# Perceiver layer with a mixture of experts: another order of the cross-attention, and the expert bias added by matrix multiplications

## The chip, the core and the metric

The kernel runs on one core of a Trainium2 chip. The metric is the device time of one launch, in microseconds (us); lower is better. TensorE is called PE here, VectorE DVE, ScalarE ACT, GpSimd POOL and SyncE SP. PE writes its results to eight banks of an accumulation memory (bank 0 to 7), each 512 float32 values wide on 128 partitions; DVE and ACT copy them from there to on-chip tiles.

## The reference

The input x is 4 sequences of 128 tokens by 128 features, the context 4 by 2048 by 128. Three residual blocks follow each other, and all of it is float32:

```python
x = x + xattn(layernorm(x), ctx)   # 2 heads, causal mask: only the first 128 context rows count
x = x + attn(layernorm(x))         # 16 heads of 8, attention over the 4 sequences at each token
x = x + ffn(layernorm(x))          # 8 experts, 2 chosen for each of 512 tokens
# xattn: softmax(q k^T / 8 + mask) v, then @ Wp.T + bp
# attn:  x @ w_tor.T + b_tor, in_proj with its bias, softmax over 4 keys, @ out_w.T + out_b
# ffn:   out[token] += weight * (gelu(x[token] @ w1[e]) @ w2[e]); return out + bias
```

The `bias` of the last line, 128 values, is what is called the expert bias below.

## The kernel before

It is one straight program with a list of instructions for each engine. An instruction waits until semaphores have reached a count, so the order in which each engine's instructions are written is the order in which they run; nothing is scheduled at run time. S is 4 (the sequences, index t), B and D are 128.

**Loads.** SP issues the context, x, a small tile, the self-attention weights `ws_sb`, then `row_sb` (six rows of biases, copied to all 128 partitions), then eight transfers of the expert weights. The semaphore `rows_in` tells that `row_sb` has landed.

**Cross-attention (about 7 to 18 us).** PE makes keys and queries, then for each t the scores of both heads (`scores(t)`, L708). DVE adds the mask and takes the row maximum (`masked(t)`, L439), ACT the exponential (`both(t)`, L316). PE turns the probabilities (`probs_turned(t)`, L753), ACT copies them (`probs_by_key(t)`, L326), and PE multiplies them by the values (`probs_out(t)`, L764). `values(0)` and `values(1)` (L722, L723) make the projected values of two sequences each, with the bias of the projection from `row_sb` added by a multiplication with an identity; ACT copies the first pair (`values_out(0)`, L321) and DVE the second (L471). The counts of tokens per expert (rank, L741 and L742) and the product of two self-attention weights (`wqkv`, L746, copied by ACT at L343) stand between these on PE. DVE then runs `residual_a(t)` and `residual_b(t)` (L482, L487), the statistics and `norm_apply` (L499) for each t, with a power on POOL (L292) between them, and `slots_taken(t)` (L424) makes the tile `take`, which says which slot of which expert a token gets.

**Self-attention (18 to 37 us).** PE transposes each normalised sequence (L779), adds a bias and projects it (L805, L810); DVE does the products, sums and softmax over four keys (L514 to L578), with one exponential on ACT in two pieces (L370). Meanwhile PE turns the slot tile (L794) for ACT to copy (`turned(k)`, L350). The sum with the residual stays in banks 3 and 4 (`X2_BANK`).

**Experts (37 to 65 us).** PE gathers the normalised tokens by slot (`gather(t)`, L884, L887) with two pairs of idle-filling matmuls (`keep_warm`, L680) between. Each engine then reads a count and branches (L898, L899 on PE): the path taken holds, for each expert e, `hidden(e)` (L911), a gelu on ACT (L385), `expert_out(e)` (L924) and a copy on DVE (`by_feature(e)`, L634). After experts 2, 5 and 7 the results are turned (L931), weighted on DVE (`gated`, L641) and added to banks 3 and 4 (`scatter`, L936). At last DVE adds the expert bias while it copies both halves out of banks 3 and 4 (L654), and SP writes each half to memory (L224).

Of the kernel before, what the change touches and what calls it, by code (L numbers as in the profile page):

```python
# [30 lines left out]
def perceiver_layer(nc, x, xT, ctxT, w_qk, w_vp, w_self, small, rows, w1, w2, out):  # L31
# [21 lines left out]
    RANK_BANK = 4  # L53
# [4 lines left out]
    XO_BANK = [0, 7, 3, 4]  # L58
    WQKV_BANK = 7
    BQKV_BANK = 3  # L60
    XNT1_BANK = [1, 5, 1, 5]
    QKV_BANK = [6, 2, 0, 7]
# [9 lines left out]
    YT_BANK = 7  # L72
# [13 lines left out]
    with ExitStack() as ctx:  # L86
# [103 lines left out]
        nbias_done bias_done centre_zeroed centre_done  # L190
# [3 lines left out]
        gate_done      qkv_done expr_done x2b_done fold_done vp_ps vp_done vp_late  # L194
# [12 lines left out]
        @block.sync  # L207
        def _(sp):
            sp.dma_start(ctx_sb[:], ctxT).then_inc(s["ctx_in"], 16)
            sp.dma_start(x_sb[:], x.rearrange("s b d -> b s d")).then_inc(s["x_in"], 16)  # L210
            sp.dma_start(small_sb[:], small).then_inc(s["small_in"], 16)
            sp.dma_start(ws_sb[:], w_self).then_inc(s["ws_in"], 16)
            sp.dma_start(row_sb[:], rows.rearrange("(o r) d -> o r d", o=1).to_broadcast([128, 6, D])).then_inc(s["rows_in"], 16)
            for p in range(E // 2):
                sp.dma_start(w1_sb[:, 2 * p:2 * p + 2], w1[:, 2 * p:2 * p + 2]).then_inc(w1_in[p], 16)
                sp.dma_start(w2_sb[:, 2 * p:2 * p + 2], w2[:, 2 * p:2 * p + 2]).then_inc(w2_in[p], 16)

            sp.wait_ge(s["most_done"], 1)
            fullest = sp.alloc_register("fullest_for_sp")
            sp.reg_load(fullest, most[0:1, 0:1])  # L220
            with sp.If_lt(fullest, LIMIT + 1):
                for t in (0, 2):
                    sp.wait_ge(s["res_done"], t + 2)
                    sp.dma_start(out[t:t + 2].rearrange("s b d -> b s d"), res[:, t:t + 2]).then_inc(s["out_done"], 16)  # L224
                sp.wait_ge(s["out_done"], 16 * 2)
            with sp.Else():
                for t in range(S):
                    sp.wait_ge(s["acc_done"], S * (E - 1) + t + 1)
                    sp.dma_start(out[t], acc[:, (E - 1) % 2, t]).then_inc(s["out_done"], 16)
                sp.wait_ge(s["out_done"], 16 * S)  # L230
# [68 lines left out]
        def _(act):  # L299
# [37 lines left out]
            both(1)  # L337
            values_out(0)
            probs_by_key(0)
            both(2)  # L340
            probs_by_key(1)
            act.wait_ge(s["wqkv_ps"], 1)
            a.activation(wqkv_sb[:].rearrange("p a d -> p (a d)"), bank[WQKV_BANK][:, 0:3 * D], ACT.Copy).then_inc(s["wqkv_done"], 1)  # L343
            both(3)
            probs_by_key(2)
# [20 lines left out]
            turned(2)  # L366
            for i in range(2):
                act.wait_ge(s["scd_done"], i + 1)
                part = slice(0, 3) if i == 0 else slice(3, S)
                a.activation(expd[:, part].rearrange("p q k h -> p (q k h)"), scd[:, part].rearrange("p q k h -> p (q k h)"), ACT.Exp, scale=QSCALE).then_inc(s["expd_done"], 1)  # L370
# [8 lines left out]
            with act.If_lt(fullest, LIMIT + 1):  # L379
# [12 lines left out]
                for e in range(E):  # L392
                    gelu(e, 0)
                    gelu(e, 1)
            with act.Else():
                for t in range(S):
                    act.wait_ge(s["xnT_ps"], S + t + 1)
                    a.activation(xnT[2][:, t], bank[XNT2_BANK[t]][:, 0:B], ACT.Copy).then_inc(s["xnT_done"], 1)

                for e in range(E):  # L400
                    if e >= 2:
                        act.wait_ge(s["y_ps"], S * (e - 1))
                    for c in range(FC):
                        act.wait_ge(s["h_ps"], FC * e + c + 1)
                        a.activation(hid[:, e % 2, c], bank[H_BANK[c]][:], ACT.Gelu).then_inc(s["h_done"], 1)

        @block.vector
        def _(dve):
# [61 lines left out]
            dve.wait_ge(s["vp_ps"], 2)  # L470
            v.tensor_copy(vp_sb[:, 2:S].rearrange("p s h d -> p (s h d)"), bank[VP_BANK[1]][:]).then_inc(s["vp_late"], 1)  # L471
            slots_taken(1)

# [52 lines left out]
            for w in range(S + 1):  # L526
# [9 lines left out]
                if w == S:  # L536
                    slots_taken(2)
                    slots_taken(3)
                if w:
                    norm_apply(1, x1[:, w - 1], w - 1)  # L540
            products(0, 1, 0, 2)
# [78 lines left out]
            ffn_bias = row_sb[:, 2:3, :].to_broadcast([128, 2, D])  # L620
# [3 lines left out]
            with dve.If_lt(fullest, LIMIT + 1):  # L624
# [7 lines left out]
                def by_feature(e):  # L632
                    dve.wait_ge(s["yT_ps"], e + 1)
                    v.tensor_copy(yT[:, :, e], bank[YT_BANK][:, 0:WIDE].rearrange("p (t n) -> p t n", n=CELL)).then_inc(s["yT_done"], 1)  # L634

# [16 lines left out]
                for t in range(0, S, 2):  # L652
                    dve.wait_ge(s["sum_ps"], t // 2 + 1)
                    v.tensor_tensor(res[:, t:t + 2], bank[X2_BANK[t // 2]][:, 0:2 * D].rearrange("p (t d) -> p t d", d=D), ffn_bias,  # L654
                                    ALU.add).then_inc(s["res_done"], 2)
            with dve.Else():

                for i in range(2):
                    v.tensor_tensor(x2b[:, 2 * i:2 * i + 2], bank[X2_BANK[i]][:, 0:2 * D].rearrange("p (t d) -> p t d", d=D), ffn_bias,
                                    ALU.add).then_inc(s["x2b_done"], 1)  # L660
# [12 lines left out]
        def _(pe):  # L673
# [37 lines left out]
            def values(i):  # L711
# [179 lines left out]

            for t in range(S):
                gather(t)
                if t < S - 2:
                    keep_warm(GATHER_WARM)
            pe.wait_ge(s["most_done"], 1)
            fullest = pe.alloc_register("fullest_for_pe")
            pe.reg_load(fullest, most[0:1, 0:1])  # L898
            with pe.If_lt(fullest, LIMIT + 1):  # L899
# [16 lines left out]
                def expert_out(e):  # L916
                    pe.wait_ge(w2_in[e // 2], 16)
                    pe.wait_ge(s["hr_done"], 2 * (e + 1))
                    if e:
                        pe.wait_ge(s["yT_done"], e)  # L920
                    else:
                        pe.wait_ge(s["xg_act"], 3)
                    for c in range(FC):
                        last = mm(bank[YT_BANK][:, 0:WIDE], w2_sb[:, e, c], hidr[:, e % 2, c], start=(c == 0), stop=(c == FC - 1))  # L924
# [106 lines left out]
```

## Time and profile before

| | us |
|---|---|
| median of 3 runs | 72.47 |
| lowest and highest | 71.53, 72.59 |
| time of the profiled execution | 72.31 |
| span of the profiled execution | 68.4 |
| PE busy | 59.2 (87%) |
| PE weight loads busy | 47.6 (70%) |
| DVE busy | 35.7 (52%) |
| ACT busy | 24.9 (36%) |
| POOL busy | 10.3 (15%) |

The span is what the trace covers; 3.9 us of the execution's time lie outside of it. The granted clock of PE is full in all 40 slices of the span. The share of the chain of work that ended last is PE 62%, DVE 16%, DMA 7%, and small parts for the rest; between 41 and 60 us it is PE alone. The input transfers run until about 20 us, and then only the output's remain. A float32 matmul shows as two records, and records of neighbouring matmuls overlap, since each holds the time until its result is written; the distance between the starts of two instructions is what one takes from PE's throughput.

### The profile page before, as it was taken

How to read it: one execution, taken by the hardware profiler on the slowest of the kernel's cores; microseconds unless marked ns; L12 is line 12 of the kernel's file. 1: busy time of each engine (PE TensorE's matmuls, PEld its weight loads, DVE VectorE, ACT ScalarE, POOL GpSimd, SP SyncE). 2: the span in 40 equal slices, each digit the busy share in tenths (PEclk: the TensorE clock that was granted, in tenths of full speed). 3: DMA queues.
4: the chain of work that ended last, by engine and by line, in shares of the span. 5: the costliest groups of instructions: out<-in, count | busy, mean ns of one | idle time of the engine just before them, and what ended most of it. 6: DMA issues, size and time to landing. Idle time of an engine off the chain costs nothing.

```text
span 68.4 us, 1153 instructions
## 1 busy us (share of the span) xinstructions
PE 59.2 (87%) x374; PEld 47.6 (70%) x374; DVE 35.7 (52%) x132; ACT 24.9 (36%) x65; POOL 10.3 (15%) x42
## 2 busy tenths in 40 slices
PE   5998689989599959999798989999999999969700
PEld 1255637967444629996596559999999999958500
DVE  1006699469999898979987760011123011411620
ACT  0615176598116526220316634542350532400000
POOL 5881640001434000000006600000000000000000
PEclk9999999999999999999999999999999999999999
DMA  0799799999730000000000000000000000000032
GB/s 0 236 345 336 206 316 415 422 415 405 302 113 0 0 0 0 0 0 0 0 0 0 5 0 10 0 0 0 0 0 0 0 0 0 0 10 0 0 89 79
DMA packets 3239, 6.33 MB, mean 93 GB/s; under 512 B 416, under 2 KB 1696, under 8 KB 3232
## 3 DMA queue, kind: packets, MB, share of 16 engines
q1 hardware_dynamic: 2800, 5.71, 23.3%
q10 hardware_dynamic: 432, 0.52, 2.1%
q8 instruction: 4, 0.07, 0.4%
q14 instruction: 3, 0.02, 0.1%
HBM read 5.97 MB, written 0.26 MB: 91 GB/s over the span
## 4 chain that ended last, share of the span: by engine, by line
PE 62%; DVE 16%; DMA 7%; issue 5%; ACT 2%; POOL 2%; SPq 1%; DVEq 0%; POOLq 0%
PE bank L924 14%; PE bank L911 14%; DMA x_sb<-in_x 7%; PE bank L810 4%; PE bank L805 4%; PE bank L936 4%; DVE pv L578 3%; PE bank L884 3%; PE bank L860 3%; PE bank L722 3%; PE bank L794 2%; PE bank L931 2%; PE bank L865 2%; POOL rstd L280 2%; DVE nscore L439 1%
## 5 line engine op out<-in xcount | busy, mean ns | idle before, releaser
L385 ACT ACTIVATE hid<-bank 128x336 f32<-128x336 f32 x16 | 7.2, 451 | 10.8 <-PE bank L911 9.8
L924 PE MATMUL bank<-hid,w_sb 128*128 128x168 f32 x64 | 10.5, 307 | 0.5 <-DVE yT L634 0.5
L911 PE MATMUL bank<-xg,w_sb 128*128 128x168 f32 x64 | 10.3, 307 | 0.3 <-DVE xg L629 0.3
L634 DVE COPY yT<-bank 128x168 f32<-128x168 f32 x8 | 2.7, 333 | 14.8 <-PE bank L924 14.8
L924 PEld LDWEIGHTS bank<-hid,w_sb 128*128 128x128 f32 x64 | 9.4, 190 | 0.7 <-issue 0.7
L911 PEld LDWEIGHTS bank<-xg,w_sb 128*128 128x128 f32 x64 | 9.4, 190 | 0.5 <-issue 0.5
L296 POOL TENSOR_TENSOR rstd<-mv,half 128x1 f32<-128x1 f32 x4 | 2.2, 551 | 15.3 <-DVE mv L495 15.3
L684 PE MATMUL bank<-const-float32-0.0 128*32 128x512 f32 (+1 forms) x6 | 3.7, 769 | 0.8 <-PEq L1024 0.8
L860 PE MATMUL bank<-ident,pv 128*128 128x128 f32 x32 | 4.2, 278 | 0.0
L860 PEld LDWEIGHTS bank<-ident,pv 128*128 128x128 f32 x32 | 3.8, 192 | 0.5 <-DVE pv L578 0.5
L316 ACT ACTIVATE prob<-nscore,nbias,nrstd 128x128 f32<-128x128 f32 x8 | 3.9, 488 | 0.4 <-DVE nbias L443 0.3
L641 DVE TENSOR_TENSOR ys<-bank,slot_gate 126x512 f32<-126x512 f32 (+1 forms) x4 | 2.1, 554 | 3.5 <-PE bank L931 3.5
L292 POOL TENSOR_TENSOR rstd<-mv,half 128x1 f32<-128x1 f32 x4 | 2.4, 592 | 9.3 <-DVE mv L495 9.3
L936 PE MATMUL bank<-ys,takeT 126*128 126x128 f32 (+1 forms) x24 | 3.3, 279 | 0.4 <-DVE ys L641 0.4
L936 PEld LDWEIGHTS bank<-ys,takeT 126*128 126x128 f32 (+1 forms) x24 | 3.0, 191 | 0.7 <-DVE ys L641 0.7
L684 PEld LDWEIGHTS bank<-const-float32-0.0 128*32 128x32 f32 x6 | 0.8, 153 | 3.5 <-issue 3.5
L810 PE MATMUL bank<-wqkv_sb,xnT 128*128 128x384 f32 x8 | 3.3, 488 | 0.0
L415 DVE BATCH_NORM_STATS2 stats<-x_sb 128x6 f32<-128x128 f32 x4 | 0.9, 281 | 4.6 <-DMA x_sb<-in_x 4.6
L805 PE MATMUL bank<-bias_sb,ident 128*128 128x384 f32 x8 | 3.2, 486 | 0.0
L514 DVE TENSOR_TENSOR qk<-qkv 128x256 f32<-128x256 f32 (+2 forms) x6 | 2.9, 508 | 0.3 <-ACT qkv L362 0.3
L578 DVE TENSOR_TENSOR pv<-pn,qkv 128x256 f32<-128x256 f32 x8 | 2.9, 420 | 0.1
L764 PE MATMUL bank<-vp_sb,probT 128*128 128x128 f32 x16 | 2.6, 286 | 0.3 <-ACT wqkv_sb L343 0.3
(122 smaller groups left out, 104.8 us busy)
## 6 DMA issues: line engine op xcount, KB each, us to landing
w_sb<-in_w SPq DMA_DIRECT2D x8, 512.0 KB, 11.4
row_sb<-in_rows SPq DMA_DIRECT2D x1, 384.0 KB, 7.1
ws_sb<-in_w_self SPq DMA_DIRECT2D x1, 320.0 KB, 4.7
ctx_sb<-in_ctxT SPq DMA_DIRECT2D x1, 256.0 KB, 3.1
xT_sb<-in_xT ACTq DMA_DIRECT2D x1, 256.0 KB, 4.3
x_sb<-in_x SPq DMA_DIRECT2D x1, 256.0 KB, 4.5
out<-acc SPq DMA_DIRECT2D x2, 128.0 KB, 2.6
wqk_sb<-in_w_qk ACTq DMA_DIRECT2D x1, 128.0 KB, 3.3
```

Of the source, the lines that this page charges most:

```text
L316: a.activation(prob[:, t, h], nscore[:, t, h], ACT.Exp, bias=nbias[:, t, h:h + 1], scale=nrstd[:, t:t + 1], accum_out=psum_row[:, t, h:h + ...
L385: a.activation(hidr[:, e % 2, 2 * c:2 * c + 2], bank[HR_BANK[e % 2][c]][:, 0:2 * WIDE].rearrange("p (c n) -> p c n", c=2), ACT.Gelu).then_ ...
L514: v.tensor_tensor(out_qk, heads_of(queries), heads_of(keys), ALU.mult).then_inc(s["qk_done"], 1)
L578: v.tensor_tensor(pv[:, q, k0:k1].rearrange("p k (h d) -> p k h d", d=HD), pn[:, q, k0:k1].rearrange("p k (h o) -> p k h o", o=1).to_broad ...
L634: v.tensor_copy(yT[:, :, e], bank[YT_BANK][:, 0:WIDE].rearrange("p (t n) -> p t n", n=CELL)).then_inc(s["yT_done"], 1)
L684: mm(bank[FOLD_BANK[1]][0:32, 0:n], zero[:, 0:32], zero[:, 0:n], start=True, stop=True)
L805: mm(bank[QKV_BANK[t]][:, 0:3 * D], ident[:], bias_sb[:].rearrange("p a d -> p (a d)"), start=True, stop=False)
L810: mm(bank[QKV_BANK[t]][:, 0:3 * D], xnT[1][:, t], wqkv_sb[:].rearrange("p a d -> p (a d)"), start=False, stop=True)\
L860: last = mm(bank[OT_BANK[q]][:, 0:B], pv[:, q, k], ident[:], start=(k == 0), stop=(k == S - 1))
L911: last = mm(bank[HR_BANK[e % 2][c // 2]][:, c % 2 * WIDE:(c % 2 + 1) * WIDE], w1_sb[:, e, c * 128:(c + 1) * 128], xg[:, e].rearrange("p t ...
L924: last = mm(bank[YT_BANK][:, 0:WIDE], w2_sb[:, e, c], hidr[:, e % 2, c], start=(c == 0), stop=(c == FC - 1))
L936: last = mm(bank[X2_BANK[t // 2]][:, t % 2 * D:(t % 2 + 1) * D], takeT[0:width(k), k, t], ys[0:width(k), k % 2, t], start=False, stop=(k = ...
```

## The change

It has five parts. In the cross-attention, PE's order is another: the values of the first pair come right after the rank, ahead of the last scores, and the weight product comes after the first `probs_out`. Several banks are assigned otherwise. ACT copies the second pair of values too, which DVE did, and copies the weight product later. The four `slots_taken` on DVE move: one stays in front of the residuals, two stand before the last `norm_apply`, one after it. ACT's first exponential of the self-attention moves ahead of its last copy of turned slots. The last expert's output goes to bank 1 instead of 7, without its wait for DVE's copy. The expert bias is added to banks 3 and 4 by multiplications with an identity during the gather: the first pair in place of the second pair of idle-filling matmuls, the second pair after the last gather. What remains for the end is a plain copy of each half, the first by DVE and the second by ACT.

```diff
@@ -52,3 +52,3 @@
     QUERY_BANK = [3, 4]
-    RANK_BANK = 4
+    RANK_BANK = 0
     SCORE_BANK = [[5, 6], [1, 2], [5, 6], [1, 2]]
...
@@ -57,7 +57,7 @@
     VP_BANK = [3, 4]
-    XO_BANK = [0, 7, 3, 4]
+    XO_BANK = [0, 3, 5, 4]
     WQKV_BANK = 7
-    BQKV_BANK = 3
-    XNT1_BANK = [1, 5, 1, 5]
-    QKV_BANK = [6, 2, 0, 7]
+    BQKV_BANK = 4
+    XNT1_BANK = [1, 7, 1, 7]
+    QKV_BANK = [6, 2, 0, 3]
     X2_BANK = [3, 4]
...
@@ -71,3 +71,3 @@
     HR_BANK = [[0, 1], [5, 6]]
-    YT_BANK = 7
+    YT_BANK = [7] * 7 + [1]
     YS_BANK = [[2, 2], [2, 2], [2, 0]]
...
@@ -222,3 +222,3 @@
       for t in (0, 2):
-          sp.wait_ge(s["res_done"], t + 2)
+          sp.wait_ge(s["res_late" if t else "res_done"], 1)
           sp.dma_start(out[t:t + 2].rearrange("s b d -> b s d"), res[:, t:t + 2]).then_inc(s["out_done"], 16)
...
@@ -337,10 +337,11 @@
   both(1)
-  values_out(0)
   probs_by_key(0)
+  values_out(0)
   both(2)
   probs_by_key(1)
-  act.wait_ge(s["wqkv_ps"], 1)
-  a.activation(wqkv_sb[:].rearrange("p a d -> p (a d)"), bank[WQKV_BANK][:, 0:3 * D], ACT.Copy).then_inc(s["wqkv_done"], 1)
+  values_out(1)
   both(3)
   probs_by_key(2)
+  act.wait_ge(s["wqkv_ps"], 1)
+  a.activation(wqkv_sb[:].rearrange("p a d -> p (a d)"), bank[WQKV_BANK][:, 0:3 * D], ACT.Copy).then_inc(s["wqkv_done"], 1)
   probs_by_key(3)
...
@@ -365,4 +366,5 @@
   turned(1)
-  turned(2)
   for i in range(2):
+      if i == 1:
+          turned(2)
       act.wait_ge(s["scd_done"], i + 1)
...
@@ -394,2 +396,4 @@
           gelu(e, 1)
+      act.wait_ge(s["sum_ps"], 2)
+      a.activation(res[:, 2:S].rearrange("p t d -> p (t d)"), bank[X2_BANK[1]][:, 0:2 * D], ACT.Copy).then_inc(s["res_late"], 1)
   with act.Else():
...
@@ -469,6 +473,2 @@
   slots_taken(0)
-  dve.wait_ge(s["vp_ps"], 2)
-  v.tensor_copy(vp_sb[:, 2:S].rearrange("p s h d -> p (s h d)"), bank[VP_BANK[1]][:]).then_inc(s["vp_late"], 1)
-  slots_taken(1)
-
 
...
@@ -536,6 +536,7 @@
       if w == S:
+          slots_taken(1)
           slots_taken(2)
-          slots_taken(3)
       if w:
           norm_apply(1, x1[:, w - 1], w - 1)
+  slots_taken(3)
   products(0, 1, 0, 2)
...
@@ -651,6 +651,4 @@
       gated(G - 1, 2, S)
-      for t in range(0, S, 2):
-          dve.wait_ge(s["sum_ps"], t // 2 + 1)
-          v.tensor_tensor(res[:, t:t + 2], bank[X2_BANK[t // 2]][:, 0:2 * D].rearrange("p (t d) -> p t d", d=D), ffn_bias,
-                          ALU.add).then_inc(s["res_done"], 2)
+      dve.wait_ge(s["sum_ps"], 1)
+      v.tensor_copy(res[:, 0:2].rearrange("p t d -> p (t d)"), bank[X2_BANK[0]][:, 0:2 * D]).then_inc(s["res_done"], 1)
   with dve.Else():
...
@@ -715,4 +713,3 @@
       else:
-          pe.wait_ge(s["most_done"], 1)
-          pe.wait_ge(s["code_done"], 1)
+          pe.wait_ge(s["query_done"], 1)
       pe.wait_ge(s["rows_in"], 16)
...
@@ -740,2 +737,3 @@
   pe.wait_ge(s["tri_done"], 1)
+  pe.wait_ge(s["fold_done"], XH)
   mm(bank[RANK_BANK][:, 0:S * E], tri_b[:], picked[:].rearrange("p t e -> p (t e)"), start=True, stop=True)
...
@@ -743,6 +741,2 @@
       .then_inc(s["rank_ps"], 1)
-  scores(3)
-  pe.wait_ge(s["fold_done"], XH)
-  mm(bank[WQKV_BANK][:, 0:3 * D], ws_sb[:, 0], ws_sb[:, 1:4].rearrange("p a d -> p (a d)"), start=True, stop=True).then_inc(s["wqkv_ps"], 1)
-  pe.wait_ge(s["ident_done"], 1)
 
...
@@ -757,7 +751,6 @@
       pe.wait_ge(s["probT_done"], t + 1)
-      pe.wait_ge(s["vp_done"], 1)
-      if t == 1:
-          pe.wait_ge(s["wqkv_done"], 1)
-      elif t >= 2:
-          pe.wait_ge(s["vp_late"], 1)
+      pe.wait_ge(s["vp_done"], t // 2 + 1)
+      if t == 0:
+          pe.wait_ge(s["most_done"], 1)
+          pe.wait_ge(s["code_done"], 1)
       for h in range(XH):
...
@@ -767,2 +760,3 @@
   values(0)
+  scores(3)
   probs_turned(0)
...
@@ -771,2 +765,3 @@
   probs_out(0)
+  mm(bank[WQKV_BANK][:, 0:3 * D], ws_sb[:, 0], ws_sb[:, 1:4].rearrange("p a d -> p (a d)"), start=True, stop=True).then_inc(s["wqkv_ps"], 1)
   probs_turned(2)
...
@@ -778,2 +773,4 @@
       pe.wait_ge(s["xn_done"], t + 1)
+      if t == 1:
+          pe.wait_ge(s["wqkv_done"], 1)
       tr(bank[XNT1_BANK[t]][:, 0:B], xn[1][:, t], ident[:]).then_inc(s["xnT_ps"], 1)
...
@@ -891,6 +888,18 @@
 
+  def ffn_bias(i):
+
+      pe.wait_ge(s["mv_done"], 2 * S + 2 * (i + 1))
+      pe.wait_ge(s["xn_done"], S + 2 * (i + 1))
+      for t in (2 * i, 2 * i + 1):
+          last = mm(bank[X2_BANK[i]][:, t % 2 * D:(t % 2 + 1) * D], ident[:], row_sb[:, 2, :], start=False, stop=True, skip_group_check=True)
+      if i:
+          last.then_inc(s["bias_ps"], 1)
+
   for t in range(S):
       gather(t)
-      if t < S - 2:
+      if t == 1:
+          ffn_bias(0)
+      if t == 0:
           keep_warm(GATHER_WARM)
+  ffn_bias(1)
   pe.wait_ge(s["most_done"], 1)
...
@@ -918,8 +927,8 @@
           pe.wait_ge(s["hr_done"], 2 * (e + 1))
-          if e:
-              pe.wait_ge(s["yT_done"], e)
-          else:
+          if e == 0:
               pe.wait_ge(s["xg_act"], 3)
+          elif YT_BANK[e] == YT_BANK[e - 1]:
+              pe.wait_ge(s["yT_done"], e)
           for c in range(FC):
-              last = mm(bank[YT_BANK][:, 0:WIDE], w2_sb[:, e, c], hidr[:, e % 2, c], start=(c == 0), stop=(c == FC - 1))
+              last = mm(bank[YT_BANK[e]][:, 0:WIDE], w2_sb[:, e, c], hidr[:, e % 2, c], start=(c == 0), stop=(c == FC - 1))
           last.then_inc(s["yT_ps"], 1)
```

The untaken path of the branch gets the same bias from the new multiplications and is changed to match; it does not run here.

**PE in the cross-attention.** The number behind bank is the bank. The rows of before begin with the rank; the two rows with `waits rows_in` begin `values(0)` and `values(1)`, L708 is `scores(3)`, L746 the weight product, L753 a turn of probabilities.

```order
L741 MATMUL bank4<-picked,tri_b 128x32 [waits tri_done,picked_done]
L742 MATMUL bank4<-picked,ones_b 128x32
L708 MATMUL bank1<-keyT,queryT 128x128 [waits score_done,query_done,key_done]
L708 MATMUL bank2<-keyT,queryT 128x128
L746 MATMUL bank7<-ws_sb 128x384 [waits fold_done]
L722 MATMUL bank3<-fold_sb,ctx_sb 128x256 [waits rows_in,bias_done,ident_done,fold_done]
L723 MATMUL bank3<-row_sb,ident 128x128
L722 MATMUL bank3<-fold_sb,ctx_sb 128x256
L723 MATMUL bank3<-row_sb,ident 128x128
L753 MATMUL bank5<-ident,prob 128x128 [waits exp_done,score_done]
L753 MATMUL bank5<-ident,prob 128x128 [waits exp_done]
L722 MATMUL bank4<-fold_sb,ctx_sb 128x256 [waits rows_in,code_done,ident_done,most_done,fold_done]
```

The same place of the change, where L719 and L720 are the values, L706 the scores and L747 the turn:

```order
L739 MATMUL bank0<-picked,tri_b 128x32 [waits fold_done,tri_done,picked_done]
L740 MATMUL bank0<-picked,ones_b 128x32
L719 MATMUL bank3<-fold_sb,ctx_sb 128x256 [waits rows_in,ident_done,query_done,fold_done]
L720 MATMUL bank3<-row_sb,ident 128x128
L719 MATMUL bank3<-fold_sb,ctx_sb 128x256
L720 MATMUL bank3<-row_sb,ident 128x128
L706 MATMUL bank1<-keyT,queryT 128x128 [waits score_done,query_done,key_done]
L706 MATMUL bank2<-keyT,queryT 128x128
L747 MATMUL bank5<-ident,prob 128x128 [waits exp_done,score_done]
L747 MATMUL bank5<-ident,prob 128x128 [waits exp_done]
L719 MATMUL bank4<-fold_sb,ctx_sb 128x256 [waits rows_in,ident_done,bias_done,fold_done]
L720 MATMUL bank4<-row_sb,ident 128x128
```

`values(0)` has come ahead of `scores(3)`, it waits for the queries instead of `bias_done`, the weight product is gone from this stretch, and the rank is in bank 0.

**ACT in the cross-attention.** Of before, from the first exponentials (L316) to the last copy of turned probabilities (L326):

```order
L316 ACTIVATE prob,psum_row<-nscore,nbias,nrstd 128x128 [waits nbias_done,nrstd_done] x4
L321 ACTIVATE vp_sb<-bank3 128x512 [waits vp_ps]
L326 ACTIVATE probT<-bank5 128x256 [waits probT_ps]
L316 ACTIVATE prob,psum_row<-nscore,nbias,nrstd 128x128 [waits nbias_done,nrstd_done] x2
L326 ACTIVATE probT<-bank6 128x256 [waits probT_ps]
L343 ACTIVATE wqkv_sb<-bank7 128x384 [waits wqkv_ps]
L316 ACTIVATE prob,psum_row<-nscore,nbias,nrstd 128x128 [waits nbias_done,nrstd_done] x2
L326 ACTIVATE probT<-bank1 128x256 [waits probT_ps]
L326 ACTIVATE probT<-bank2 128x256 [waits probT_ps]
```

The same place of the change:

```order
L316 ACTIVATE prob,psum_row<-nscore,nbias,nrstd 128x128 [waits nbias_done,nrstd_done] x4
L326 ACTIVATE probT<-bank5 128x256 [waits probT_ps]
L321 ACTIVATE vp_sb<-bank3 128x512 [waits vp_ps]
L316 ACTIVATE prob,psum_row<-nscore,nbias,nrstd 128x128 [waits nbias_done,nrstd_done] x2
L326 ACTIVATE probT<-bank6 128x256 [waits probT_ps]
L321 ACTIVATE vp_sb<-bank4 128x512 [waits vp_ps]
L316 ACTIVATE prob,psum_row<-nscore,nbias,nrstd 128x128 [waits nbias_done,nrstd_done] x2
L326 ACTIVATE probT<-bank1 128x256 [waits probT_ps]
L346 ACTIVATE wqkv_sb<-bank7 128x384 [waits wqkv_ps]
L326 ACTIVATE probT<-bank2 128x256 [waits probT_ps]
```

ACT has one more copy of 512 columns (L321 from bank 4), copies the first turned probabilities before the first values, and copies the weight product (L343, now L346) after the last exponentials.

**PE from the first gather to the branch.** Of before:

```order
L884 MATMUL bank0<-take,xn2 128x336 [waits xn_done,turn_done]
L680 MATMUL bank2<-warm 128x512 x2
L884 MATMUL bank1<-take,xn2 128x336 [waits xn_done]
L680 MATMUL bank2<-warm 128x512 x2
L884 MATMUL bank5<-take,xn2 128x336 [waits xn_done]
L884 MATMUL bank6<-take,xn2 128x168 [waits gates_read,xn_done]
L887 MATMUL bank7<-take,xn2 128x168
L898 TENSOR_LOAD most [waits most_done]
L899 COMPARE_AND_BRANCH
```

The same place of the change, where L894 are the bias multiplications and L881 and L884 the gather:

```order
L881 MATMUL bank0<-take,xn2 128x336 [waits xn_done,turn_done]
L678 MATMUL bank2<-warm 128x512 x2
L881 MATMUL bank1<-take,xn2 128x336 [waits xn_done]
L894 MATMUL bank3<-row_sb,ident 128x128 [waits xn_done,mv_done]
L894 MATMUL bank3<-row_sb,ident 128x128
L881 MATMUL bank5<-take,xn2 128x336 [waits xn_done]
L881 MATMUL bank6<-take,xn2 128x168 [waits gates_read,xn_done]
L884 MATMUL bank7<-take,xn2 128x168
L894 MATMUL bank4<-row_sb,ident 128x128 [waits xn_done,mv_done]
L894 MATMUL bank4<-row_sb,ident 128x128
L907 TENSOR_LOAD most [waits most_done]
L908 COMPARE_AND_BRANCH
```

One pair of idle-filling matmuls has gone, and four bias multiplications have come, two of them between the last gather and the register load of the branch.

## Rows read from the trace of the kernel before

**Rows 1.** The chain that ended last, cross-attention: start us, us, what.

```profile
14.24 0.04 DVE vp_sb L471
14.85 0.08 DVE take L424
15.45 0.36 DVE x1a L482
16.67 0.34 DVE x1a L482
```

**Rows 2.** Timeline, PE from 9.4: start us, us, engine, line, tile, count [idle before <-releaser].

```profile
9.54 0.18 PE L742 MATMUL bank<-picked,ones_b 128*128 128x32 bf16 x1
11.20 0.59 PE L722 MATMUL bank<-fold_sb,ctx_sb 128*128 128x256 f32 x2
12.51 0.38 PE L753 MATMUL bank<-ident,prob 128*128 128x128 f32 x2
14.25 0.61 PE L764 MATMUL bank<-vp_sb,probT 128*128 128x128 f32 x4
```

**Rows 3.** Timeline, ACT and DVE in the same stretch.

```profile
12.71 0.60 ACT L321 ACTIVATE vp_sb<-bank 128x512 f32<-128x512 f32 x1 [1.40 <-PE bank L723]
13.20 0.38 ACT L326 ACTIVATE probT<-bank 128x256 f32<-128x256 f32 x1
13.47 0.49 ACT L316 ACTIVATE prob<-nscore,nbias,nrstd 128x128 f32<-128x128 f32 x1
18.07 0.35 DVE L482 SCALAR_TENSOR_TENSOR x1a<-bank,rsum,x_sb 128x128 f32<-128x128 f32 x1
```

**Rows 4.** Timeline of SP's queue; DMA table of the page (KB, us from issue to landing).

```profile
2.73 0.43 SPq L213 DMA_DIRECT2D row_sb<-in_rows  x1
row_sb<-in_rows SPq DMA_DIRECT2D x1, 384.0 KB, 7.1
```

**Rows 5.** Timeline, DVE from 20.8 to 29.9.

```profile
20.82 0.88 DVE L424 TENSOR_TENSOR take<-slot_no,code 128x336 f32<-128x336 bf16 x2
22.40 0.76 DVE L514 TENSOR_TENSOR qk<-qkv 128x256 f32<-128x256 f32 x2 [0.32 <-ACT qkv L362]
27.29 0.36 DVE L562 TENSOR_TENSOR scd<-sc,scm 128x192 f32<-128x192 f32 x1
28.35 0.75 DVE L521 TENSOR_REDUCE sc<-qk 128x64 f32<-128x576 f32 x1
29.45 0.48 DVE L566 TENSOR_REDUCE exps<-expd 128x48 f32<-128x192 f32 x1 [0.35 <-ACT expd L370]
```

**Rows 6.** The chain at 26 and 39.

```profile
26.55 0.22 PE bank L838 x2
39.09 0.43 PE bank L680 x2
```

**Rows 7.** PE's register load: duration ns min/median/max, first to last start; timeline at the gather's end.

```profile
L898 PEldq TENSOR_LOAD <-most x1: 486/486/486, 39.7 to 39.7; - x1
40.12 0.75 DVE L629 COPY xg<-bank 128x336 f32<-128x336 f32 x2 [0.51 <-PE bank L884]
40.97 2.52 PE L911 MATMUL bank<-xg,w_sb 128*128 128x168 f32 x16 [0.32 <-DVE xg L629]
```

**Rows 8.** Timeline, PE in the last experts.

```profile
58.78 1.31 PE L924 MATMUL bank<-hid,w_sb 128*128 128x168 f32 x8
60.60 1.38 PE L924 MATMUL bank<-hid,w_sb 128*128 128x168 f32 x8 [0.52 <-DVE yT L634]
61.81 1.06 PE L936 MATMUL bank<-ys,takeT 126*128 126x128 f32 x8
```

**Rows 9.** Timeline at the end; the output DMAs and PE's branches by line.

```profile
64.52 0.87 DVE L654 TENSOR_TENSOR acc<-bank,row_sb 128x256 f32<-128x256 f32 x2 [0.54 <-PE bank L936]
L224 SPq DMA_DIRECT2D out<-acc x2: 399/656/912, 65.0 to 65.4; - x2
L899 PEldq COMPARE_BRANCH  x2: 92/1692/3292, 40.2 to 64.0; - x2
```

More of the change, by code:

```diff
@@ L189, in perceiver_layer @@
         names = """xT_in wqk_in wvp_in small_in wqc_ps wqc_done key_ps key_done query_ps query_done fold_ps nrstd_done
-        nbias_done bias_done centre_zeroed centre_done
+        nbias_done bias_done bias_ps res_late centre_zeroed centre_done
         owner_zeroed owner_low owner_pad x_in ctx_in ws_in rows_in most_done res_done out_done acc_done
@@ L193, in perceiver_layer @@
         rstd_done idx_done mask_zeroed mask_done slot_done tor_zeroed tor_done pick_done pickw_done
-        gate_done      qkv_done expr_done x2b_done fold_done vp_ps vp_done vp_late
+        gate_done      qkv_done expr_done x2b_done fold_done vp_ps vp_done
         score_done exp_done probT_ps probT_done wqkv_ps wqkv_done bqkv_ps bqkv_done turn_ps turn_done xnT_ps xnT_done
@@ L337, in _ @@
             both(1)
+            probs_by_key(0)
             values_out(0)
-            probs_by_key(0)
             both(2)
             probs_by_key(1)
+            values_out(1)
+            both(3)
+            probs_by_key(2)
             act.wait_ge(s["wqkv_ps"], 1)
             a.activation(wqkv_sb[:].rearrange("p a d -> p (a d)"), bank[WQKV_BANK][:, 0:3 * D], ACT.Copy).then_inc(s["wqkv_done"], 1)
-            both(3)
-            probs_by_key(2)
             probs_by_key(3)
@@ L619, in _ @@
                     norm_apply(2, x2_of(w - 1), w - 1)
-            ffn_bias = row_sb[:, 2:3, :].to_broadcast([128, 2, D])
             dve.wait_ge(s["most_done"], 1)
@@ L633, in by_feature @@
                     dve.wait_ge(s["yT_ps"], e + 1)
-                    v.tensor_copy(yT[:, :, e], bank[YT_BANK][:, 0:WIDE].rearrange("p (t n) -> p t n", n=CELL)).then_inc(s["yT_done"], 1)
+                    v.tensor_copy(yT[:, :, e], bank[YT_BANK[e]][:, 0:WIDE].rearrange("p (t n) -> p t n", n=CELL)).then_inc(s["yT_done"], 1)
                 def gated(k, t0, t1):
@@ L651, in _ @@
                 gated(G - 1, 2, S)
-                for t in range(0, S, 2):
-                    dve.wait_ge(s["sum_ps"], t // 2 + 1)
-                    v.tensor_tensor(res[:, t:t + 2], bank[X2_BANK[t // 2]][:, 0:2 * D].rearrange("p (t d) -> p t d", d=D), ffn_bias,
-                                    ALU.add).then_inc(s["res_done"], 2)
+                dve.wait_ge(s["sum_ps"], 1)
+                v.tensor_copy(res[:, 0:2].rearrange("p t d -> p (t d)"), bank[X2_BANK[0]][:, 0:2 * D]).then_inc(s["res_done"], 1)
             with dve.Else():
                 for i in range(2):
-                    v.tensor_tensor(x2b[:, 2 * i:2 * i + 2], bank[X2_BANK[i]][:, 0:2 * D].rearrange("p (t d) -> p t d", d=D), ffn_bias,
-                                    ALU.add).then_inc(s["x2b_done"], 1)
+                    dve.wait_ge(s["bias_ps"], 1)
+                    v.tensor_copy(x2b[:, 2 * i:2 * i + 2].rearrange("p t d -> p (t d)"), bank[X2_BANK[i]][:, 0:2 * D]).then_inc(s["x2b_done"], 1)
                 dve.wait_ge(s["gate_done"], 1)
@@ L918, in expert_out @@
                     pe.wait_ge(s["hr_done"], 2 * (e + 1))
-                    if e:
+                    if e == 0:
+                        pe.wait_ge(s["xg_act"], 3)
+                    elif YT_BANK[e] == YT_BANK[e - 1]:
                         pe.wait_ge(s["yT_done"], e)
-                    else:
-                        pe.wait_ge(s["xg_act"], 3)
                     for c in range(FC):
-                        last = mm(bank[YT_BANK][:, 0:WIDE], w2_sb[:, e, c], hidr[:, e % 2, c], start=(c == 0), stop=(c == FC - 1))
+                        last = mm(bank[YT_BANK[e]][:, 0:WIDE], w2_sb[:, e, c], hidr[:, e % 2, c], start=(c == 0), stop=(c == FC - 1))
                     last.then_inc(s["yT_ps"], 1)
```

## The prediction

> **What bounds the kernel now.** I read the chain that ended last first, then the timeline at each of its stalls, then the tables of single lines. Where PE runs without a gap only less work helps; where the chain waits, an order can help. The change touches four such waits and adds one piece of work.
>
> In the cross-attention the chain goes through DVE. The second pair of values is copied by DVE at 14.24, `slots_taken(1)` follows at 14.85, and only then comes the first residual, at 15.45 [rows 1]. The result it reads was ready earlier: PE's first `probs_out` started at 14.25 and was done after 0.61, at 14.86 [rows 2]. The second residual starts at 16.67, 1.22 later, because the second `probs_out` had waited for ACT's copy of the weight product. After it DVE sets the pace: the third starts at 18.07, 1.40 later [rows 3]. The next wait is 0.35 of DVE for ACT's first self-attention exponential, which ends at 29.42 [rows 5]. The third is DVE's copy at the end of the gather, which PE awaits for 0.32 [rows 7]. The fourth is PE's wait of 0.52 before the last expert's output [rows 8]. From 41 to 60 the chain is PE alone, and nothing of that changes. At the end DVE copies both halves one after the other and SP writes them [rows 9].
>
> **1. Cross-attention.** The new start is set by a transfer. `values(0)` needs `row_sb`; it was issued at 2.73 and took 7.1, so it is there at 9.83 [rows 4]. Before, `values(0)` ran at 11.20 and found it there. Now PE has finished the rank at about 9.6 (the rank's last record starts at 9.54) [rows 2] and must wait for it; 0.07 for the release gives 9.90. What a step takes of PE: a `values` 1.31 (11.20 to 12.51) [rows 2]; a 128-wide multiplication 0.22 [rows 6], so scores or a `probs_out`, two of them, 0.44, and the weight product, three times as wide, 0.65; a turn 0.22, since 12.51 to 14.25 holds two turns and one `values` [rows 2].
>
> So: `values(0)` 9.90, `scores(3)` 11.21, turn 11.65, `values(1)` 11.87, turn 13.18, `probs_out(0)` 13.40, done 0.61 later at 14.01. DVE's first residual starts at 14.06 instead of 15.45, as its own queue is free: `masked(3)` is released by the scores at 11.7 instead of running at 11.2, and the rank's three short instructions and one `take` follow until 13.4. The copy and the second `take` are gone from there. On PE the weight product follows at 13.84, the next turn at 14.49, `probs_out(1)` at 14.71, done at 15.32. DVE would be ready for it at 14.06 + 1.22 = 15.28. So the second residual starts at 15.37, **1.30 earlier** than 16.67, and from there DVE paces as before: the third at 16.77.
>
> ACT must keep up. It has one more 512-wide copy, 0.49 from start to start (12.71 to 13.20), a copy of turned probabilities 0.27 (13.20 to 13.47), an exponential 0.49 [rows 3]. The first turn is done at 12.03, so 12.05 + 0.27 + 0.49 + 2 x 0.49 = 13.79, when the copy for `probs_out(1)` starts; it ends, with 0.38 [rows 3], at 14.17, before 14.71. The second values' copy ends its share at 14.55, the last two exponentials at 15.53, and then the last turn and `probs_out(2)` are done at about 16.65, 0.12 ahead of the third residual. This is the thinnest margin. The weight product's copy, done by 16.3, is needed at the second transpose, near 18.1.
>
> **2. The slot tiles.** Before the last `norm_apply` stood two `take` (0.88 in all) [rows 5], now stand two again, so this costs nothing: they lie under POOL's power. The third comes behind, some 0.41 of DVE, where DVE had 0.32 of idle before the first products [rows 5]. I take **+0.05**, bounds 0 and +0.10.
>
> **3. The exponential.** The differences it needs are done at 27.65 (27.29 + 0.36), so it no longer waits behind a copy of turned slots. DVE's sum can then start when the sums of products end, at 29.10 (28.35 + 0.75), instead of 29.45 [rows 5]: **-0.35**. What is late next is DVE itself. The copy of turned slots is needed only by the scatter, past 50.
>
> **4. The bias on PE.** The first pair replaces two idle-filling matmuls of 0.43 together by two multiplications of 0.22 [rows 6]: 0. The second pair, 0.44, stands between the last gather and the branch. PE was idle there for 0.32 [rows 7], counted from the end of results. The register load does not come behind them in time: it started at 39.7 and took 0.49, while gather was still running [rows 7], so the branch is over by 40.3 and PE waits for DVE. Bounds: nothing if it fills the idle time, +0.44 if the branch or the pair delays the first expert in full. I take **+0.10**, which is 0.44 less 0.32.
>
> **5. The last expert.** Eight records of one expert's output take 1.14 of PE's pace (the chain has them so, and 58.78 + 1.14 = 59.92 is where the next could have begun); it began at 60.60. The scatter behind it began at 61.81, and without the wait it would at 59.92 + 1.14 = 61.06 [rows 8]: **-0.75**. Cover: the gelu is long done, DVE's last copy would end near 61.6, and the turn that needs it comes at 61.9, behind 0.88 of scatter.
>
> **6. The end.** DVE's two additions of 0.42 run back to back until 65.39; ACT's copy of 256 columns, 0.38 [rows 3], could end at 65.3. But SP issues the second output at 65.4, and its first issue lasts from 65.0 for 0.40 [rows 9], so SP was hardly waiting for data. **-0.02**; the copying in parallel is worth next to nothing.
>
> Sum: -1.30 + 0.05 - 0.35 + 0.10 - 0.75 - 0.02 = -2.27. The profiled execution took 72.31 (span 68.4 and 3.9 around it), and 72.31 - 2.27 = 70.0. It was 0.16 below the median of the runs, 72.47, which would give 70.2; I say **70.0**.
>
> **The rivals.**
> - *The biases land early* (0.10). All but one term of part 1 hangs on 9.83. With `row_sb` there by 9.6, PE gains 0.26 more: 69.7. For it: the landing at 9.83 was never tested by a waiting instruction. The Trainium skill (DMA: Bandwidth & Descriptors, Queues, rings and completion order) says that each DMA engine consumes the descriptors of one queue in ring order; by that rule the weights issued behind `row_sb` should not hold it up, and the time would be this one. Whether they do, no row here tells apart; the landing of 7.1 us speaks against much haste.
> - *Small slips* (0.15). ACT misses its margin of 0.12, or the bias pair costs 0.44: about +0.35, 70.4.
> - *The last expert still waits* (0.05), for something behind DVE's copy: without part 5, 70.8. Against it: the profile names DVE's copy, and the gelu of expert 7 is over a microsecond earlier.
> - *The biases land late* (0.12). Every microsecond that `row_sb` is late now costs one, as `scores(3)` is queued behind it. At 11.0 nothing of part 1 is left: -1.1, 71.2. It shares the transfers' time with the weights, and runs may differ.
> - *The same, decisive* (0.04): slower than before. With the landing beyond 9.83 + 2.3 = 12.1 the loss eats all gains; at 13.8 it is 1.7 over, 74.0. For it there is only that the wait is new; against it, that it needs over 9 us of flight instead of 7.1.
> - *A stall for code* (0.04). PE's two branches take 0.09 and 3.29 us, the long one being the jump over the untaken path at the end, from 64.0 [rows 9]; it ends 1.1 before the span does, and hides. With three more instructions on PE and one on ACT the first branch could meet such a stall: 3.29 less the 0.6 that PE waits there anyway is +2.7, and 72.7. The Trainium skill (Runtime: NRT & Kernel Launch, Instruction fetch mechanics) says that a taken branch to code outside the window already fetched stalls for a fetch. The rows agree for the jump at the end, and for the first branch, which falls through, they show none.
>
> **How the numbers follow.** The forecast has 0.50, the rivals 0.10, 0.15, 0.05, 0.12, 0.04 and 0.04. The range runs from 69.4, below the early landing with some slack, to 71.2, at the late one: about 0.2 is left out. Two per cent of 72.47 is 1.45, about what a measurement of this kernel can tell from no change, and the limit is 71.0. Forecast, early landing, slips and most of the waiting expert are under it: 0.77 faster. The late landing, the code stall and the rest make 0.19 within, the decisive landing 0.04 slower.
>
> **What would show it.** In the changed profile `values(0)` should start near 9.9 after a wait of PE; the first residuals near 14.1, 15.4 and 16.8; the first transpose of normalised tokens near 16.7 instead of 18.01; DVE's sum of exponentials without a wait for ACT; the first expert's matmul 1.5 earlier than 40.97; no idle time of PE before the last expert's output; the end of PE 2.3 earlier; and a second output whose issue follows the first without a pause. Wrong would be: a start of `values(0)` past 10.5, ACT behind PE in the turns, an idle PE after the branch, or a granted clock below full.

## The result

| | before | change |
|---|---|---|
| median, us | 72.41 of 4 runs | 67.96 of 4 runs (67.62 to 68.05) |
| ratio, with its 95% interval | | 0.939 (0.932 to 0.947) |
| profiled execution, us | 72.31 | 67.93 |
| its span, us | 68.4 | 66.1 |
| outside the span, us | 3.9 | 1.8 |

The change is 6% faster, where 3% was forecast. The span is 2.25 us shorter, and the prediction's sum was 2.27. The other 2.1 us come from outside the span, where the prediction had carried 3.9 over as a constant. In all four runs of the change the part outside is 1.8 or 1.9. Of the kernel before, 37 executions were timed beside the experiments, and in 36 of them it is 3.5 to 4.3. An execution that lies 1.5% above the fastest of its kernel counts as slow and is left out of the ratios and their intervals; one of the kernel before, of 207.39 us, is among these.

The head of the page of the change, and its row for the queue q8, which fetches instructions:

```profile
span 66.1 us, 1167 instructions
PE 59.5 (90%) x380; PEld 48.9 (74%) x380; DVE 34.7 (53%) x130; ACT 25.8 (39%) x67; POOL 10.3 (16%) x42
...
PEclk9999999999999999999999999999999999999999
...
q8 instruction: 5, 0.08, 0.6%
```

PE is busy for about as long as before (59.5 against 59.2) in a shorter span; its granted clock is full throughout.

**The cross-attention.** The timeline of the change, the same stretch as [rows 2, 3], with the biases' transfer of [rows 4]:

```profile
9.68 0.67 PE L719 MATMUL bank<-fold_sb,ctx_sb 128*128 128x256 f32 x2
11.16 0.49 PE L706 MATMUL bank<-keyT,queryT 64*128 64x128 f32 x4
13.38 0.61 PE L757 MATMUL bank<-vp_sb,probT 128*128 128x128 f32 x4
14.12 0.35 DVE L482 SCALAR_TENSOR_TENSOR x1a<-bank,rsum,x_sb 128x128 f32<-128x128 f32 x1 [0.54 <-PE bank L757]
15.41 0.35 DVE L482 SCALAR_TENSOR_TENSOR x1a<-bank,rsum,x_sb 128x128 f32<-128x128 f32 x1
16.92 0.35 DVE L482 SCALAR_TENSOR_TENSOR x1a<-bank,rsum,x_sb 128x128 f32<-128x128 f32 x1
...
row_sb<-in_rows SPq DMA_DIRECT2D x1, 384.0 KB, 6.3
```

The three residuals were forecast for 14.06, 15.37 and 16.77. `row_sb` landed after 6.3 us this time, at 9.03, so `values(0)` did not wait for it and began at 9.68. The scores began 1.48 later, not 1.31, and so at 11.16 against 11.21 forecast.

**The slot tiles and the exponential.** The timeline where [rows 5] stood:

```profile
21.27 0.76 DVE L514 TENSOR_TENSOR qk<-qkv 128x256 f32<-128x256 f32 x2
...
27.21 0.75 DVE L521 TENSOR_REDUCE sc<-qk 128x64 f32<-128x576 f32 x1
27.88 0.47 DVE L567 TENSOR_REDUCE exps<-expd 128x48 f32<-128x192 f32 x1
```

The first products come 1.13 earlier than in [rows 5]. The sum of exponentials comes 1.57 earlier, with no idle time named before it.

**The gather.** The timeline, and the register load of PE (ns, start), against [rows 7]:

```profile
38.54 0.75 DVE L629 COPY xg<-bank 128x336 f32<-128x336 f32 x2 [0.52 <-PE bank L881]
38.91 0.61 PE L894 MATMUL bank<-row_sb,ident 128*128 128x128 f32 x4
39.39 2.52 PE L920 MATMUL bank<-xg,w_sb 128*128 128x168 f32 x16
...
L907 PEldq TENSOR_LOAD <-most x1: 482/482/482, 38.3 to 38.3; - x1
```

The second bias pair (38.91) lies under DVE's copy, which ends at 39.29, and the first expert begins 0.10 after that, as it did before. It begins 1.58 earlier than 40.97. The register load is done before the bias pair runs.

**The end.** The timeline, SP's output DMAs and PE's branches, against [rows 8, 9]:

```profile
57.20 2.45 PE L933 MATMUL bank<-hid,w_sb 128*128 128x168 f32 x16
...
61.37 1.16 PE L945 MATMUL bank<-ys,takeT 84*128 84x128 f32 x8 [0.39 <-DVE ys L641]
62.12 0.43 DVE L653 COPY acc<-bank 128x256 f32<-128x256 f32 x1 [0.47 <-PE bank L945]
62.56 0.38 ACT L398 ACTIVATE acc<-bank 128x256 f32<-128x256 f32 x1 [5.09 <-PE bank L945]
...
L224 SPq DMA_DIRECT2D out<-acc x2: 398/827/1256, 62.6 to 63.0; - x2
...
L908 PEldq COMPARE_BRANCH  x2: 92/1829/3566, 38.9 to 61.7; - x2
```

The last scatter of the kernel before, from its timeline:

```profile
63.70 1.16 PE L936 MATMUL bank<-ys,takeT 84*128 84x128 f32 x8 [0.39 <-DVE ys L641]
```

The outputs of the last two experts are one row of 16 records with no wait between. The last scatter starts 2.33 earlier than before. ACT's copy ends at 62.94, 2.45 earlier than DVE's second addition did, but SP's two issues are still 0.4 apart, and the second lasts 1.26 instead of 0.91, so the span gains 2.25.

### The profile page after: what moved, and what is told of

It reads as the page before. It is cut to its first block, busy times and chain, and to the rows that moved or that the text cites. A ratio compares the mean times of both kernels' runs of the same rounds, so it can differ in the third digit from the quotient of the medians.

```text
span 66.1 us, 1167 instructions
## 1 busy us (share of the span) xinstructions
PE 59.5 (90%) x380; PEld 48.9 (74%) x380; DVE 34.7 (53%) x130; ACT 25.8 (39%) x67; POOL 10.3 (16%) x42
## 4 chain that ended last, share of the span: by engine, by line
PE 55%; DVE 25%; DMA 7%; issue 5%; ACT 2%; POOL 1%; SPq 1%; DVEq 0%
PE bank L920 14%; PE bank L933 14%; DMA x_sb<-in_x 7%; PE bank L945 4%; PE bank L881 3%; DVE pv L579 3%; DVE qk L514 3%; PE bank L719 3%; PE bank L857 3%; PE bank L706 2%; DVE sc L521 2%; DVE x L487 2%; DVE x1a L482 2%; PE bank L940 2%; PE bank L862 2%
## 5 line engine op out<-in xcount | busy, mean ns | idle before, releaser
L316 ACT ACTIVATE prob<-nscore,nbias,nrstd 128x128 f32<-128x128 f32 x8 | 3.9, 492 | 0.4 <-DVE nbias L447 0.4
L363 ACT ACTIVATE qkv<-bank 128x384 f32<-128x384 f32 x4 | 2.0, 492 | 1.9 <-PE bank L807 1.9
```

The costliest lines, as they stand in the source:

```text
L316: a.activation(prob[:, t, h], nscore[:, t, h], ACT.Exp, bias=nbias[:, t, h:h + 1], scale=nrstd[:, t:t + 1], accum_out=psum_row[:, t, h:h + ...
```

## The experiments

All of them are told here, twelve kernels in three groups. "Outside" is the time of the profiled execution less its span. The spans are those of the profiled executions too. The number of PE's instructions is that of the built program, each 64 bytes, and counts the untaken path of the branch. Each ratio is taken against executions of the kernel before from the same session, whose medians were 72.49, 72.31 and 72.56 for the three groups.

| kernel | PE instructions | median, us | ratio (95%) | span | outside |
|---|---|---|---|---|---|
| before | 1489 | 72.41 | 1 | 68.4 | 3.9 |
| change | 1505 | 67.96 | 0.939 (0.932 to 0.947) | 66.1 | 1.8 |
| b_pe16 | 1505 | 70.34 | 0.970 (0.966 to 0.975) | 68.3 | 1.8 |
| b_dve4 | 1489 | 72.53 | 1.001 (0.998 to 1.003) | 68.6 | 4.2 |
| a_pe16 | 1489 | 70.48 | 0.973 (0.968 to 0.978) | 66.2 | 4.0 |
| a_dve4 | 1505 | 68.46 | 0.943 (0.937 to 0.949) | 66.5 | 1.8 |
| p_cross | 1491 | 69.15 | 0.959 (0.952 to 0.965) | 67.0 | 1.8 |
| p_last | 1489 | 71.61 | 0.990 (0.986 to 0.994) | 68.2 | 4.0 |
| p_exp | 1489 | 71.90 | 0.992 (0.989 to 0.995) | 68.2 | 4.1 |
| p_bias | 1503 | 70.06 | 0.970 (0.965 to 0.974) | 68.2 | 1.8 |
| b_1491 | 1491 | 70.24 | 0.967 (0.961 to 0.973) | 68.4 | 1.8 |
| a_1617 | 1617 | 68.20 | 0.944 (0.934 to 0.953) | 66.0 | 1.8 |
| a_1745 | 1745 | 70.20 | 0.968 (0.962 to 0.974) | 66.2 | 4.0 |
| a_1747 | 1747 | 68.40 | 0.942 (0.935 to 0.949) | 66.3 | 1.8 |

### Whose code is it?

The change also alters the lengths of the engines' programs: PE from 1489 to 1505 instructions, DVE from 251 to 247, ACT from 153 to 155. Theory P: the length of PE's program sets the time outside the span. Theory D: the length of DVE's does. Theory T: it is how the last copies end. Code that never runs separates them.

b_pe16, the kernel before with eight more matmuls at the end of the untaken path:

```diff
                 expert_out(E - 1)
+                keep_warm(8)
```

> The kernel before, with 8 more idle-filling matmuls at the end of PE's untaken path, so that PE's program has 1505 instructions as in the change instead of 1489; nothing of it runs. Theory P (where the end of PE's program lies in the fetched blocks of code sets the time after the span): span 68.4 as before, time outside it 1.8 instead of 3.9, time 70.3, ratio 0.97. Theory D (the same of DVE's program) and theory T (the time outside the span depends on how the last copies end, not on code): 72.4, ratio 1.00, 3.9 outside.

b_dve4, the kernel before with a shorter untaken path on DVE:

```diff
                     for t in range(S):
+                        if e == E - 1 and t >= 2:
+                            continue
```

> The kernel before, with the last two of 32 accumulations left out of DVE's untaken path, so that DVE's program has 247 instructions as in the change instead of 251. Theory D: span 68.4, 1.8 outside it, time 70.3, ratio 0.97. Theories P and T: 72.4, ratio 1.00, 3.9 outside.

a_pe16, the change with PE's untaken path cut back to the old length:

```diff
-                        for c in range(FC):
+                        for c in range(FC if e < E - 1 else FC - 1):
```

> The change, with 4 of the matmuls of the last expert left out of PE's untaken path, so that PE's program has 1489 instructions as in the kernel before. Theory P: span 66.1, time outside it back to 3.9, time 70.0, ratio to before 0.967. Theories D and T: 68.0, ratio 0.939.

a_dve4, the change with DVE's program at the old length:

```diff
+                for _ in range(4):
+                    v.memset(warm[0:1, 0:1], 0.0)
```

> The change, with 4 one-element memsets added to DVE's untaken path, so that DVE's program has 251 instructions as in the kernel before. Theory D: span 66.1, time outside it back to 3.9, time 70.0, ratio 0.967. Theories P and T: 68.0, ratio 0.939.

Of the three lengths PE's decides, in both directions. The kernel before gets 2.15 us faster by sixteen instructions that never run. The change loses 2.5 us when it is cut back, 2.2 of them outside the span. DVE's length does nothing: its two kernels keep their outside times, in 14 runs together. Theories D and T fall. ACT's length is 153 in b_pe16 and 155 in a_pe16, against their outcome, so it is not ACT's either. The spans stay within 0.4 of the kernels they came from. In all of these kernels the program's length, its end and the place to which PE jumps behind the untaken path move together, so that "length" stands for any of the three.

### What is each part worth?

p_cross is the kernel before with all of the diff in the cross-attention's part; p_last with the bank and the wait of the last expert; p_exp with the moved exponential; p_bias with the bias on PE and the two copies. The four kernels' edits are the hunks of the diff shown, and together they are the change. The parts of p_last and p_exp that change the order:

```diff
-    YT_BANK = 7
+    YT_BANK = [7] * 7 + [1]
...
-                    if e:
+                    if e == 0:
+                        pe.wait_ge(s["xg_act"], 3)
+                    elif YT_BANK[e] == YT_BANK[e - 1]:
                         pe.wait_ge(s["yT_done"], e)
-                    else:
-                        pe.wait_ge(s["xg_act"], 3)
...
```

```diff
-            turned(2)
             for i in range(2):
+                if i == 1:
+                    turned(2)
```

> The kernel before with the cross-attention's new orders alone (PE, ACT, the banks and the four slot tiles); PE's program has 1491 instructions. If the parts of the span add up as in the prediction: first residual near 14.1, span about 1.2 shorter (the trace of the change has the transposes 1.14 earlier), 67.2. The time outside the span stays 3.9 if the limit in PE's program lies between 1491 and 1505, so 71.2; it is 1.8, and the time 69.0, if the limit lies between 1489 and 1491. Rival: the earlier start is eaten by a later wait, span 68.0 or more.

> The kernel before with the last expert's output in bank 1 and without its wait, alone; PE's program keeps 1489 instructions. By the prediction's part 5 the span is 0.75 shorter, 67.6, time outside 3.9, 71.7. Rival: it still waits, or what follows waits instead (the copy for the turn), and the span is shorter by under 0.3.

> The kernel before with ACT's first self-attention exponential ahead of the last copy of turned slots, alone; PE's program keeps 1489 instructions. By part 3 the span is 0.35 shorter, 68.0, and the time 72.1. Rival: PE's or ACT's next step waits in its place, no change.

> The kernel before with the expert bias added on PE and the two halves copied by DVE and ACT, alone; PE's program has 1503 instructions. The prediction costed the span at +0.10 and -0.02, so 68.4. Theory P with a limit at or below 1503: 1.8 outside the span and 70.3, so that this part alone holds the whole unforeseen gain; with a limit at 1504 or 1505: 72.4.

The chain of p_cross, start and us:

```profile
14.00 0.36 DVE x1a L480
15.30 0.36 DVE x1a L480
```

In [rows 1] they stand at 15.45 and 16.67. The span of this profiled execution is 1.4 shorter; the median of the four spans is 67.35 against 68.5 beside them, 1.2 shorter, as was expected. p_cross also fell to the short time outside, with only two instructions more: the limit lies between 1489 and 1491. Of the two times expected for it, 71.2 was for a limit above 1491, and 69.0, for this one, is near the 69.15 measured.

The chain of p_last, start and us:

```profile
41.40 2.52 PE bank L911 x16
...
59.37 2.28 PE bank L924 x16
```

From the first expert to the end of the sixteenth record it is 20.25 (41.40 to 61.65). Before, the same way ended at 61.98 and began at 40.97, 21.01. The difference, 0.76, is part 5 of the prediction. The span of this one execution shows only 0.2 of it, since PE was 0.43 later from `values(0)` on (11.63 against 11.20), where nothing was changed; so the stretch is compared and not the span. The ten runs' median is 0.7 below the runs beside it.

The timeline of p_exp at the exponential:

```profile
27.66 0.36 ACT L371 ACTIVATE expd<-scd 128x192 f32<-128x192 f32 x1 [0.66 <-DVE scd L563]
28.33 0.75 DVE L522 TENSOR_REDUCE sc<-qk 128x64 f32<-128x576 f32 x1
28.55 0.59 ACT L350 ACTIVATE takeT<-bank 84x512 f32<-84x512 f32 x1 [0.54 <-PE bank L795]
29.00 0.47 DVE L567 TENSOR_REDUCE exps<-expd 128x48 f32<-128x192 f32 x1
```

The exponential runs when its input is there, and DVE's sum starts at 29.00 instead of 29.45: 0.45, where 0.35 was forecast. The sum starts 0.08 before the record ahead of it has ended; the prediction had put it at the end.

The timeline of p_bias behind the gather:

```profile
40.48 0.61 PE L896 MATMUL bank<-row_sb,ident 128*128 128x128 f32 x4
40.97 2.23 PE L922 MATMUL bank<-xg,w_sb 128*128 128x168 f32 x14
```

The first expert begins at 40.97, to the hundredth as before. The pair costs nothing. As a step of the computation this part is worth little in the span (68.2 against 68.4), and nearly its whole gain of 2.2 us is that it makes PE's program 14 instructions longer.

### Is it a limit or an edge?

Instructions are fetched in blocks. The 5 transfers on q8, 0.08 MB, are of 16384 bytes each in the trace, 256 instructions of 64 bytes. They are taken to be PE's, as one of them starts 1.0 us after PE's jump over the untaken path in the kernel before (64.99 after 64.0) and 0.9 after it in the change (62.63 after 61.7). If the limit is an edge of such blocks, it must come back 256 instructions further on. The next four kernels have this addition to the untaken path, with 1 in b_1491, the kernel before, and with 56, 120 and 121 in a_1617, a_1745 and a_1747, the change:

```diff
                 expert_out(E - 1)
+                keep_warm(1)
```

> The kernel before with one idle-filling matmul (2 instructions) added at the end of PE's untaken path: 1491 instructions on PE, nothing else changed. Theory P with its limit between 1489 and 1491: span 68.4, 1.8 outside it, 70.2, ratio 0.97. If the cross-attention's new orders made the time outside short in another way: 72.4.

> The change with 112 more instructions in PE's untaken path, 1617 in all. Both forms of theory P (a limit that recurs with every block of 256, or one that is passed once) say 1.8 outside the span and 68.0.

> The change with 240 more instructions in PE's untaken path, 1745 in all, which is 1489 + 256. If the limit is an edge of the 16384-byte blocks (256 instructions of 64 bytes) in which the code is fetched, the time outside is back at 4.0 and the time 70.1. If a program only has to be longer than 1489 or so: 1.8 and 68.0.

> The change with 242 more instructions in PE's untaken path, 1747 in all, 1491 + 256. A recurring edge: 1.8 outside again and 68.0, against 70.1 for 1745. A limit passed once: 68.0 as well, and 1745 the same.

b_1491 holds one matmul more than the kernel before, in a place that is never reached, and is 2.3 us faster. a_1745 has the long time outside and a_1747 the short one, 256 instructions above 1489 and 1491, and a_1617, between them, has the short one. So it is not a limit that is passed once: it came back after one block, as an edge of blocks would. The page of a_1745 counts the same fetches as that of the change:

```profile
span 66.2 us, 1167 instructions
...
q8 instruction: 5, 0.08, 0.5%
```

The pages of the kernel before, p_last and a_1617 count 4, as a page ends with the span. The transfers are recorded beyond it. The DMA views of the kernel before and of the change, both from 66 to 69 us:

```profile
q8 instruction: 1, 0.02, 1.9%
...
q8 instruction: 1, 0.02, 2.2%
```

The first is a fetch that starts at 68.56, 0.20 behind the end of the span; the second starts at 66.01, 0.10 ahead of it. Each of the fourteen kernels has five such fetches, and the last one lands 1.0 to 1.3 us behind the end of the span where the time outside is long and 0.9 to 1.4 where it is short. So the fetches themselves do not differ. Had PE to wait for the last one in the kernels with the long time alone, about 1.1 of the 2.2 us would be the landing; the rest would need another reason.

The Trainium skill (Runtime: NRT & Kernel Launch, Instruction fetch mechanics) says that code is fetched in blocks of 16 KiB, 256 instructions, the next one while the present one runs, and that crossing an edge is mostly hidden. The size agrees with the period measured here. On the hiding the measurement decides: with PE's program at 1489 or 1745 instructions, something that follows the period of the blocks costs 2.2 us. The likely reading is that PE's way out of the program crosses an edge into the block that is still being fetched, when PE's jump lands just ahead of that edge. The 207.39 us execution of the kernel before fits it: its span was 205.7 and the time outside 1.7, with the same 1489 instructions, as if the block had come in time. But this is an inference. No record shows what PE executes behind the span, and 1489 is 47 instructions short of a multiple of 256, so that the edge does not lie where the built program ends, counted from its own start.

## Why the prediction was wrong

By its own steps:

- **The time around the span.** The step that failed is the last one of the sum, "the profiled execution took 72.31 (span 68.4 and 3.9 around it), and 72.31 - 2.27 = 70.0". It took the 3.9 over unchanged and gave no reason for it. It became 1.8. b_pe16, a_pe16, b_1491, a_1745 and a_1747 show that the length of PE's program sets it. With 1.8 in its place the same sum gives 67.9, against 67.93 measured. The range, 69.4 to 71.2, was made of terms inside the span alone. That the six terms of the sum add up to the measured gain of the span, 2.25, is partly luck, as the list shows.
- **The code stall.** That rival had the right kind of cause, code that is fetched, and the wrong place and sign. It counted three more instructions on PE, where the built program has sixteen. It put a loss of 2.7 us at PE's first branch, where the row still shows 0.09 us; what the longer program brought was a gain behind the end. It was given 0.04.
- **Part 1, cross-attention**, forecast at -1.30. The first two residuals came 0.04 to 0.06 later than forecast, the third 0.15 later: the step from the second to the third took 1.51, where 1.40 was carried over from before. It is 1.51 in p_cross and in a_pe16 too, so it belongs to the new order; its reason stays open. The first products came 1.13 earlier, so this part and part 2 together were 0.12 short.
- **The biases' landing.** It was 0.8 earlier than in the trace of before, so the wait that the prediction put at the start of the stretch did not occur; PE's own pace was slower by 0.17, and the two nearly cancelled. The start was right by luck. The condition of the rival of the early landing was met; by it the stretch should have gained 0.26 more, and it did not. The wait itself is real. In a_pe16, whose cross-attention is that of the change, the transfer took 7.1 again, and PE waited:

```profile
10.08 0.67 PE L719 MATMUL bank<-fold_sb,ctx_sb 128*128 128x256 f32 x2 [0.21 <-DMA row_sb<-in_rows]
```

It began 0.25 behind the landing at 9.83, where the prediction had put 0.07 for the release. The first residual started at 14.52 there, 0.40 later than in the change. About half of it is this wait, the rest was there before it (the scores ahead of the rank at 9.22 instead of 9.04).

- **Part 2, the slot tiles**, +0.05: not seen apart from part 1.
- **Part 3, the exponential**, -0.35: right in mechanism, -0.45 in p_exp, and -0.44 between the first products and the sum in the change.
- **Part 4, the bias on PE**, +0.10: it was 0.00 in p_bias. The reason given, that the register load runs ahead, holds (in the change 38.3, before the pair at 38.91), and the lower bound was the right value.
- **Part 5, the last expert**, -0.75: 0.76 in p_last, and 2.33 less 1.58, 0.75, in the change.
- **Part 6, the end**, -0.02: the data were 0.12 earlier by ACT's copy, and SP's second issue came 2.41 earlier (65.42 before, 63.01 in the change), 0.08 more than the 2.33; with the longer second issue nothing of it reached the span.

The steps inside the span sum up as forecast because small errors of both signs cancelled: -0.10 and -0.10 in parts 3 and 4 against +0.12 in parts 1 and 2 and a longer last issue.

## What to carry to other kernels

The time of a launch is the span and something around it, and the second term belongs into a prediction and into an experiment as well: note it for every run, and when an edit changes the length of PE's program, compare kernels at the same length, which code in an untaken path gives at no cost in the span here (68.3 and 68.4 in b_pe16 and b_1491, against 68.4). Two kernels that differ by one unreached matmul were 2.3 us apart here, more than any one deliberate part of the change; a gain measured on the total alone would have been credited to the bias. Inside the span, reading which wait ends last and shifting the rows by it gave each part to about 0.15 us.

## What the hardware showed that was not expected

- Time outside the span, in the profiled executions: 1.8 us with PE's program at 1491, 1503, 1505, 1617 and 1747 instructions, 3.9 to 4.2 at 1489 and 1745, 256 apart. Where the stretch with the long time below 1489 begins was not tried.
- PE's jump over its untaken path at the end took 3.3 to 3.8 us in every kernel whatever the length (3.57 in the change), and stayed hidden behind the output's landing.
- The same transfer of 384 KB, with the same issues ahead of it, landed after 5.8 (a_dve4) to 7.1 us (before, a_pe16), and in the new order PE waits for it at the late end of that range alone.
- In the change, the two `values` multiplications and their biases took 1.48 of PE's pace before the scores instead of 1.31. It is 1.48 in p_cross and a_pe16 as well, so it comes with the order. What slows them was not settled.
